# The last tanh of a recurrence writes to PSUM instead of SBUF, and VectorE's multiply with accumulation and its product for h read it there

## The chip, the cores and the metric

The kernel runs on one core of one Trainium2 chip. The metric is the device time of one execution in microseconds (us). Durations of single instructions are in nanoseconds (ns) where the trace gives them so. The engines are named as the profile names them: PE is TensorE's matmul, PEld its weight load, ACT is ScalarE, DVE is VectorE, POOL is GpSimd, SP is SyncE.

## The reference

The input is a graph of 2048 nodes with 128 features and an adjacency matrix. Four blocks follow each other, each on the layer-normalized features and with a residual addition: masked attention by cosine similarity, a gated mixture of 8 experts, additive graph attention, and at last a recurrence over the 2048 rows, one row at a time. The change lies in the recurrence alone. Cut to what is computed (U_f, V_f and b_f reach no output, since f_t is not used):

```python
xi, xg, xo = xt @ U_i + b_i, xt @ U_c + b_c, xt @ U_o + b_o
def step(carry, xs):                       # 2048 steps, h and c have 128 values
    h, c = carry
    i_t = sigmoid(xi_t + h @ V_i)
    g_t = tanh(xg_t + h @ V_c)
    o_t = sigmoid(xo_t + h @ V_o)
    c_new = h * c + i_t * g_t
    h_new = o_t * tanh(c_new)
    return (h_new, c_new), h_new
```

## The kernel before

The first three blocks and the layer normalizations take the first 469 us of the span. Then comes one loop over t = 0 to 2047, written out in full on each of PE, ACT and DVE; the order on each engine is the order of the code, and semaphores tie the engines together. There is one sequence, so every quantity of a step is a column of 128 partitions x 1 element: h, c and the gates are never larger than that. Each step runs as follows.

**PE.** After the wait on `h_ready` it makes nine matmuls of one column each, three for every gate (L498 or, for the very first, L478; L500; L502): h is given to it as two fp16 numbers, a rounded part `h_high` and a remainder `h_low`, and the weights are split likewise. The sums land in column t % 64 of one of PSUM's banks 0 to 5, where the gate's bias and input were put for 64 steps at a time. Then PE runs two or three matmuls whose results nobody reads (`keep_busy`, L460), and loads the first weights of the next step (L505).

**ACT.** Four activations: L664 is the sigmoid of gate i, to SBUF; L666 is the tanh of gate g, which it writes to column 0 of PSUM's bank 6 + t % 2; L668 is the sigmoid of gate o, to `OZ` in SBUF; and L672 is the tanh of c_new. L672 forms c_new on the way: its input is g (the PSUM column that L666 wrote, read three times over by a broadcast), its scale is the column `sig_i` and its bias the column `hc` = h * c, both pointers into SBUF. It writes tanh(c_new) three times, to columns 0, 2 and 4 of `TZ`; columns 1 and 3 hold a rounding constant.

**DVE.** L982 and L983 make two scaled copies of o in `OZ`. L987 waits on `parts_ready` until these two and L672 are done, and then multiplies the five columns of `TZ` with the five of `OZ`: the five products give h's rounded part, the sum of them h's remainder. It is recorded as two instructions, the multiply (CUSTOM_DVE_ANT_0) and the reading of the accumulator, and the second raises `h_ready`, for which PE waits. Behind it, L989 makes h itself in fp32 from column 4 of `TZ` and of `OZ`, L993 makes c from g in PSUM, and L996 makes h * c for the bias of the next step's L672 (the semaphore `cell_ready`).

`TZ` and `OZ` are both in `work`, a large tensor in SBUF whose parts change their use from block to block, and both are double by t % 2:

```python
TZ = region(SMALL + 24, 10, "p (q s) -> p q s", q=2)
OZ = region(SMALL + 36, 10, "p (q s) -> p q s", q=2)
```

Ahead of the loop DVE sets the constants with memsets (L975 to L977), the last of which raises `h_ready` for the first step. PE waits ahead of the loop for `ft_copied`, which ACT raises with the copies (L549) of the normalized and transposed rows out of the banks 6 and 7.

Of the kernel before, what the change touches and what calls it, by code (L numbers as in the profile page):

```python
# [27 lines left out]
ROUND_H = 1.5 * 2.0 ** 12  # L28
# [20 lines left out]
def build_program(nc, a, out):  # L49
# [4 lines left out]
    NCH = N // CH  # L54
# [10 lines left out]
    with ExitStack() as ctx:  # L65
# [3 lines left out]
        def sem(name):  # L69
            return ctx.enter_context(nc.semaphore(name))  # L70
# [48 lines left out]
        def region(at, words, pattern=None, **sizes):  # L119
            view = work[:, at:at + words]  # L120
            return view.rearrange(pattern, **sizes) if pattern else view
# [28 lines left out]
        SMALL = N  # L150
        c_, hc, sig_i = (region(SMALL + 2 * k, 2) for k in range(3))
        h_low = region(SMALL + 6, 1).bitcast(FP16)
        h_high = region(SMALL + 14, 6).bitcast(FP16).rearrange("p (q s) -> p q s", q=2)
        TZ = region(SMALL + 24, 10, "p (q s) -> p q s", q=2)
        OZ = region(SMALL + 36, 10, "p (q s) -> p q s", q=2)
        result = region(3 * N, N, "p (c t d) -> p c t d", c=NCH, t=TPC)
        mask_words = MASK[:, 0:3, :].rearrange("p t n -> p (t n)").bitcast(FP32)
# [7 lines left out]
        Vlow = mask_words[:, VH_AT:VH_AT + NGATE * P // 2].bitcast(FP16).rearrange("p (g d) -> p g d", g=NGATE)  # L165

        psum = ctx.enter_context(nc.psum_tensor("psum", [P, 8, CH], FP32))

        def bank(k):
            return psum[:, k, :]  # L170
# [20 lines left out]
        ft_transposed, ft_copied = sem("ft_transposed"), sem("ft_copied")  # L191
# [334 lines left out]
        def _(act):  # L526
# [134 lines left out]
            for t in range(N):  # L661
# [9 lines left out]
                    act.wait_ge(cell_ready, 2 * t + 2)  # L671
                    nc.scalar.activation(TZ[:, t % 2, 0:5:2], bank(6 + t % 2)[:, 0:1].to_broadcast([P, 3]), ACT.Tanh,  # L672
                                         bias=hc[:, q], scale=sig_i[:, q]).then_inc(parts_ready, 1)
# [3 lines left out]
        def _(dve):  # L677
            v = nc.vector
            chain = Chain(dve, dve_chain)
# [123 lines left out]
            s = g[0]  # L803
# [132 lines left out]
            s = g[1]  # L936
# [33 lines left out]

            layernorm(range(NT - TPC, NT))

            for part, value in ((TZ[:, :, 1:2], ROUND_H), (TZ[:, :, 3:4], ROUND_H), (OZ[:, :, 1:2], -1.0), (OZ[:, :, 3:4], 1.0),
                                (h_high[:, 0, 0:1], 0.0), (h_high[:, 1, 0:1], 0.0)):
                chain.step(v.memset(part, value))  # L975
            v.memset(hc[:, 0:1], 0.0).then_inc(cell_ready, 1)
            v.memset(h_low[:, 0:1], 0.0).then_inc(h_ready, 1)  # L977
            for t in range(N):
                q, r = slice(t % 2, t % 2 + 1), slice(1 - t % 2, 2 - t % 2)
                tz, oz, h = TZ[:, t % 2, :], OZ[:, t % 2, :], HH[:, t:t + 1]  # L980
                dve.wait_ge(o_ready, t + 1)
# [45 lines left out]
```

## Time and profile before

| | |
|---|---|
| median of 3 runs | 2797.67 us (2795.16 to 2800.89) |
| profiled execution | 2799.04 us, of which 2797.0 us are the span from the first to the last instruction |
| ahead of the recurrence, the recurrence, behind it | 469 us, 2320 us, 8 us |
| busy share of PE, DVE, ACT, POOL over the span | 84%, 66%, 52%, 2% |

The busy shares name no bound here: most of PE's busy time are the matmuls that nobody reads, and the work of a step is a chain that goes from engine to engine and back. The chain of work that ended last, and a single step of it in the timeline, say more.

### The profile page before, as it was taken

How to read it: one execution, taken by the hardware profiler on the slowest of the kernel's cores; microseconds unless marked ns; L12 is line 12 of the kernel's file. 1: busy time of each engine (PE TensorE's matmuls, PEld its weight loads, DVE VectorE, ACT ScalarE, POOL GpSimd, SP SyncE). 2: the span in 40 equal slices, each digit the busy share in tenths (PEclk: the TensorE clock that was granted, in tenths of full speed). 3: DMA queues.
4: the chain of work that ended last, by engine and by line, in shares of the span. 5: the costliest groups of instructions: out<-in, count | busy, mean ns of one | idle time of the engine just before them, and what ended most of it. 6: DMA issues, size and time to landing. Idle time of an engine off the chain costs nothing.

```text
span 2797.0 us, 80828 instructions
## 1 busy us (share of the span) xinstructions
PE 2337.2 (84%) x27238; PEld 1348.0 (48%) x27238; DVE 1848.7 (66%) x15056; ACT 1459.4 (52%) x8470; POOL 62.8 (2%) x54
## 2 busy tenths in 40 slices
PE   5989868888888888888888888888888888888887
PEld 4753356444444444444444444444444444444444
DVE  6575678666666666666666666666666666666666
ACT  5442235555555555555555555555555555555554
POOL 0021021000000000000000000000000000000000
PEclk8989889999999999999999999999999999999999
DMA  7010000000000000000000000000000000000000
GB/s 264 2 31 1 0 1 7 2 2 2 2 2 2 2 2 2 2 2 2 2 2 2 2 2 2 2 2 2 2 2 2 2 2 2 2 2 2 2 2 17
DMA packets 12744, 27.19 MB, mean 10 GB/s; under 512 B 1957, under 2 KB 9640, under 8 KB 10282
## 3 DMA queue, kind: packets, MB, share of 16 engines
q1 hardware_dynamic: 10266, 21.51, 2.2%
q8 instruction: 213, 3.49, 0.5%
q14 instruction: 201, 1.65, 0.2%
q10 hardware_dynamic: 2064, 0.55, 0.1%
HBM read 21.00 MB, written 1.05 MB: 8 GB/s over the span
## 4 chain that ended last, share of the span: by engine, by line
ACT 45%; PE 28%; DVE 15%; issue 10%; DMA 1%; SPq 0%; POOL 0%; DVEq 0%; ACTq 0%
ACT work L672 22%; ACT work L664 12%; PE psum L478 12%; DVE work L987 10%; ACT work L668 6%; ACT psum L666 4%; PE psum L502 3%; PE psum L344 3%; PE psum L406 2%; PE psum L500 2%; PE psum L460 2%; PE psum L357 2%; DVE work L908 1%; DMA work<-in_adj_dram 1%; DVE FT L946 1%
## 5 line engine op out<-in xcount | busy, mean ns | idle before, releaser
L460 PE MATMUL psum<-MASKT,identity_b 128*128 128x448 bf16 x6076 | 1478.6, 351 | 0.0
L500 PEld LDWEIGHTS psum<-work,MASK 128*128 128x128 f16 x6144 | 503.8, 96 | 852.2 <-issue 839.8
L664 ACT ACTIVATE work<-psum 128x1 f32<-128x1 f32 x2048 | 352.3, 172 | 1046.0 <-PE psum L502 1046.0
L672 ACT ACTIVATE work<-psum,work 128x3 f32<-128x3 f32 x2048 | 727.0, 355 | 0.0
L982 DVE TENSOR_SCALAR work<-work 128x1 f32<-128x1 f32 x2048 | 313.3, 153 | 546.0 <-ACT work L668 546.0
L502 PE MATMUL psum<-work,MASK 128*128 128x1 f16 x6144 | 641.9, 163 | 0.0
L500 PE MATMUL psum<-work,MASK 128*128 128x1 f16 x6144 | 641.9, 163 | 0.0
L478 PE MATMUL psum<-work,MASK 128*128 128x1 f16 x2048 | 333.8, 163 | 355.7 <-DVE work L987 353.9
L460 PEld LDWEIGHTS psum<-MASKT,identity_b 128*128 128x128 bf16 x6076 | 435.9, 96 | 184.6
L502 PEld LDWEIGHTS psum<-work,MASK 128*128 128x128 f16 x6144 | 502.6, 95 | 0.0
L498 PE MATMUL psum<-work,MASK 128*128 128x1 f16 x4096 | 488.4, 163 | 0.0
L987 DVE CUSTOM_DVE_ANT_0 work<-work 128x5 f16<-128x5 f32 x2048 | 342.0, 167 | 174.4
L993 DVE SCALAR_TENSOR_TENSOR work<-psum,work 128x1 f32<-128x1 f32 x2048 | 432.1, 211 | 0.0
L996 DVE TENSOR_TENSOR work<-work 128x1 f32<-128x1 f32 x2048 | 327.7, 160 | 71.3
L668 ACT ACTIVATE work<-psum 128x1 f32<-128x1 f32 x2048 | 353.0, 172 | 0.0
L498 PEld LDWEIGHTS psum<-work,MASK 128*128 128x128 f16 x4096 | 348.2, 96 | 0.0
L666 ACT ACTIVATE psum<-psum 128x1 f32<-128x1 f32 x2048 | 325.6, 159 | 0.0
L989 DVE TENSOR_TENSOR work<-work 128x1 f32<-128x1 f32 x2048 | 315.6, 154 | 0.0
L983 DVE TENSOR_SCALAR work<-work 128x1 f32<-128x1 f32 x2048 | 294.9, 144 | 0.0
L505 PEld LDWEIGHTS <-MASK 128*128 128x128 f16 x2048 | 208.1, 102 | 172.8 <-ACT FT L549 1.0
L987 DVE DVE_READ_ACCUMULATOR2_ANT work<- 128x1 f16 x2048 | 174.1, 85 | 0.0
L809 DVE SCALAR_TENSOR_TENSOR FT<-psum,MASKT 128x512 f32<-128x512 f32 x64 | 43.9, 691 | 46.4 <-PE psum L357 46.2
(153 smaller groups left out, 1350.2 us busy)
## 6 DMA issues: line engine op xcount, KB each, us to landing
work<-in_adj_dram SPq DMA_DIRECT2D x16, 1024.0 KB, 4.9
work<-in_L_ffn_Wd_dram SPq DMA_DIRECT2D x4, 512.0 KB, 6.8
out_dram<-work SPq DMA_DIRECT2D x4, 256.0 KB, 2.7
W<-in_L_ffn_W_dram ACTq DMA_DIRECT2D x1, 256.0 KB, 2.9
watt<-in_L_gnn_w_att_dram ACTq DMA_DIRECT2D x2, 64.0 KB, 6.0
work<-in_L_gnn_Wq_dram SPq DMA_DIRECT2D x1, 64.0 KB, 7.6
Wfc<-in_L_gnn_W_fc_dram ACTq DMA_DIRECT2D x1, 64.0 KB, 5.7
bfc<-in_L_gnn_b_fc_dram ACTq DMA_DIRECT2D x1, 64.0 KB, 5.8
```

The source lines that it names most:

```text
L460: nc.tensor.matmul(bank(b)[:, HALF:CH], identity_b[:], MASKT[:, part % NGATE, 0:CH - HALF], start=False, stop=False, skip_group_check=True)
L478: return pe.add_instruction(mybir.InstMatmult(name=nc.get_next_instruction_name(), engine=mybir.EngineType.PE, ins=[pe.lower_ap(moving), p ...
L498: nc.tensor.matmul(into, Vparts[:, gate, 1, :], h_high[:, q, 0:1], start=False, stop=False, skip_group_check=True)
L500: nc.tensor.matmul(into, Vparts[:, gate, 0, :], h_high[:, q, 0:1], start=False, stop=False, skip_group_check=True)
L502: nc.tensor.matmul(into, Vlow[:, gate, :], h_low[:, q:q + 1], start=False, stop=True, skip_group_check=True).then_inc(summed, 1)
L664: nc.scalar.activation(sig_i[:, q], bank(NGATE * k)[:, col:col + 1], ACT.Sigmoid, scale=1.0 / SCALE_G).then_inc(i_ready, 1)
L666: nc.scalar.activation(bank(6 + t % 2)[:, 0:1], bank(NGATE * k + 1)[:, col:col + 1], ACT.Tanh, scale=1.0 / SCALE_G).then_inc(cell_ready, 1)
L668: nc.scalar.activation(OZ[:, t % 2, 4:5], bank(NGATE * k + 2)[:, col:col + 1], ACT.Sigmoid, scale=1.0 / SCALE_G).then_inc(o_ready, 1)
L672: nc.scalar.activation(TZ[:, t % 2, 0:5:2], bank(6 + t % 2)[:, 0:1].to_broadcast([P, 3]), ACT.Tanh, bias=hc[:, q], scale=sig_i[:, q]).then ...
L987: v.tensor_tensor_reduce(h_high[:, 1 - t % 2, 0:5], tz, oz, 1.0, 0.0, ALU.mult, ALU.add, h_low[:, r]).then_inc(h_ready, 1)
L993: v.scalar_tensor_tensor(c_[:, q], bank(6 + t % 2)[:, 0:1], sig_i[:, q], hc[:, q], ALU.mult, ALU.add).then_inc(state_ready, 1)
L996: v.tensor_tensor(hc[:, r], h, c_[:, q], ALU.mult).then_inc(cell_ready, 1)
```

## The change

`TZ` becomes five columns (8 to 12) of PSUM's bank 6 and of bank 7. L672 therefore writes into the bank from which it reads g, and the multiply L987 and the product L989 take one input from PSUM and one from SBUF. The rounding constants in `TZ` are set later: since the banks 6 and 7 are still in use by the transposes, DVE waits for `ft_copied` first, and the memsets stand between the one that raises `cell_ready` and the one that raises `h_ready`. The recurrence's code is otherwise as it was; its DVE lines have numbers higher by 3 afterwards.

```diff
-        TZ = region(SMALL + 24, 10, "p (q s) -> p q s", q=2)
...
         psum = ctx.enter_context(nc.psum_tensor("psum", [P, 8, CH], FP32))
+        TZ = psum[:, 6:8, 8:13]
...
-            for part, value in ((TZ[:, :, 1:2], ROUND_H), (TZ[:, :, 3:4], ROUND_H), (OZ[:, :, 1:2], -1.0), (OZ[:, :, 3:4], 1.0),
+            for part, value in ((OZ[:, 0, 1:2], -1.0), (OZ[:, 1, 1:2], -1.0), (OZ[:, :, 3:4], 1.0),
                                 (h_high[:, 0, 0:1], 0.0), (h_high[:, 1, 0:1], 0.0)):
                 chain.step(v.memset(part, value))
             v.memset(hc[:, 0:1], 0.0).then_inc(cell_ready, 1)
+            dve.wait_ge(ft_copied, 4 * NCH)
+            chain.step(v.memset(TZ[:, 0, 1:4:2], ROUND_H))
+            chain.step(v.memset(TZ[:, 1, 1:4:2], ROUND_H))
             v.memset(h_low[:, 0:1], 0.0).then_inc(h_ready, 1)
             for t in range(N):
```

The instructions of DVE from the memsets ahead of the loop to the first product for h, before (a row is line, operation, output and inputs by tensor, shape, and the semaphores it waits for):

```order
366 L975 MEMSET work 128x2
367 L975 MEMSET work 128x2 [waits dve_chain] x3
368 L975 MEMSET work 128x1 [waits dve_chain] x2
369 L976 MEMSET work 128x1 [waits dve_chain]
370 L977 MEMSET work 128x1
371 L982 TENSOR_SCALAR work<-work 128x1 [waits o_ready]
372 L983 TENSOR_SCALAR work<-work 128x1
373 L987 ISA work<-work 128x5 [waits parts_ready]
374 L987 ISA work 128x1
375 L989 TENSOR_TENSOR work<-work 128x1
```

The same place of DVE in the changed kernel:

```order
369 L975 MEMSET work 128x1 [waits dve_chain] x2
370 L976 MEMSET work 128x1 [waits dve_chain]
371 L978 MEMSET psum 128x2 [waits ft_copied]
372 L979 MEMSET psum 128x2 [waits dve_chain]
373 L980 MEMSET work 128x1 [waits dve_chain]
374 L985 TENSOR_SCALAR work<-work 128x1 [waits o_ready]
375 L986 TENSOR_SCALAR work<-work 128x1
376 L990 ISA work<-psum,work 128x5 [waits parts_ready]
377 L990 ISA work 128x1
378 L992 TENSOR_TENSOR work<-psum,work 128x1
```

The memset that raises `h_ready` (L977, now L980) stands behind a wait on ACT's copies and two memsets to PSUM. In the loop the multiply and the product have the same places and waits as before, with one input from PSUM. On PE and ACT no instruction has moved; L672's output is PSUM.

## Rows read from the trace of the kernel before

**Rows 1.** The page's chain of work that ended last, share of the span by line.

```profile
ACT work L672 22%; ACT work L664 12%; PE psum L478 12%; DVE work L987 10%; ACT work L668 6%; ACT psum L666 4%; PE psum L502 3%; PE psum L344 3%; PE psum L406 2%; PE psum L500 2%; PE psum L460 2%; PE psum L357 2%; DVE work L908 1%; DMA work<-in_adj_dram 1%; DVE FT L946 1%
```

**Rows 2.** Timeline of one step: start us, us, engine, line, operation [idle before, releaser].

```profile
1500.36 0.16 DVE L996 TENSOR_TENSOR work<-work 128x1 f32<-128x1 f32 x1
...
1500.40 0.73 PE L460 MATMUL psum<-MASKT,identity_b 128*128 128x448 bf16 x3
1500.43 0.17 ACT L664 ACTIVATE work<-psum 128x1 f32<-128x1 f32 x1 [0.51 <-PE psum L502]
1500.50 0.16 ACT L666 ACTIVATE psum<-psum 128x1 f32<-128x1 f32 x1
1500.58 0.17 ACT L668 ACTIVATE work<-psum 128x1 f32<-128x1 f32 x1
1500.70 0.35 ACT L672 ACTIVATE work<-psum,work 128x3 f32<-128x3 f32 x1
...
1500.78 0.15 DVE L982 TENSOR_SCALAR work<-work 128x1 f32<-128x1 f32 x1 [0.27 <-ACT work L668]
1500.86 0.14 DVE L983 TENSOR_SCALAR work<-work 128x1 f32<-128x1 f32 x1
1501.08 0.17 DVE L987 CUSTOM_DVE_ANT_0 work<-work 128x5 f16<-128x5 f32 x1
1501.17 0.09 DVE L987 DVE_READ_ACCUMULATOR2_ANT work<- 128x1 f16 x1
...
1501.31 0.16 PE L478 MATMUL psum<-work,MASK 128*128 128x1 f16 x1 [0.18 <-DVE work L987]
...
1501.56 0.17 ACT L664 ACTIVATE work<-psum 128x1 f32<-128x1 f32 x1 [0.51 <-PE psum L502]
```

**Rows 3.** Timelines of the loop's beginning and end, same columns.

```profile
467.71 1.07 ACT L549 COPY FT<-psum 128x512 f32<-128x512 f32 x2 [1.15 <-PE psum L293]
468.02 0.06 DVE L977 MEMSET work<- 128x1 f16 x1
468.84 0.18 PE L478 MATMUL psum<-work,MASK 128*128 128x1 f16 x1 [0.73 <-ACT FT L549]
469.10 0.17 ACT L664 ACTIVATE work<-psum 128x1 f32<-128x1 f32 x1 [0.32 <-PE psum L502]
...
2789.03 0.17 ACT L664 ACTIVATE work<-psum 128x1 f32<-128x1 f32 x1 [0.51 <-PE psum L502]
```

**Rows 4.** Groups of ACT by line and shape: count | busy us, mean ns | idle before.

```profile
L672 ACT ACTIVATE work<-psum,work 128x3 f32<-128x3 f32 x2048 | 727.0, 355 | 0.0
L664 ACT ACTIVATE work<-psum 128x1 f32<-128x1 f32 x2048 | 352.3, 172 | 1046.0 <-PE psum L502 1046.0
L666 ACT ACTIVATE psum<-psum 128x1 f32<-128x1 f32 x2048 | 325.6, 159 | 0.0
L616 ACT ACTIVATE G<-psum,b 128x512 f32<-128x512 f32 x16 | 10.9, 684 | 15.9 <-PE psum L406 9.0 <-PE psum L380 4.9 <-POOL work L267 1.7
L570 ACT ACTIVATE work<-psum 128x1024 f32<-128x1024 f32 x4 | 4.1, 1023 | 8.7 <-PE psum L316 8.7
```

**Rows 5.** Groups of DVE by line and shape, same columns.

```profile
L993 DVE SCALAR_TENSOR_TENSOR work<-psum,work 128x1 f32<-128x1 f32 x2048 | 432.1, 211 | 0.0
...
L996 DVE TENSOR_TENSOR work<-work 128x1 f32<-128x1 f32 x2048 | 327.7, 160 | 71.3
...
L819 DVE TENSOR_SCALAR wrow<-empty 128x4 f32<-128x4 f32 x4 | 0.7, 170 | 0.1
...
L817 DVE TENSOR_TENSOR den<-psum,empty 128x4 f32<-128x4 f32 x4 | 0.7, 162 | 0.1
L916 DVE TENSOR_TENSOR s_shift<-s_src,s_max 128x4 f32<-128x4 f32 x4 | 0.6, 161 | 0.1
L816 DVE TENSOR_SCALAR empty<-psum 128x4 f32<-128x4 f32 x4 | 0.6, 155 | 1.9 <-PE psum L344 1.9
...
L975 DVE MEMSET work<- 128x2 f32 x4 | 0.2, 60 | 0.2
```

## The prediction

> **What bounds the kernel now.** I read the chain of work that ended last first. It shows which lines set the end: L672, L664, L478, L987, L668 and L666, all of them of the recurrence, hold 66% of the span between them, and L672 alone has 22% [rows 1]. Next I read the first and the last L664 of the loop: 469.10 and 2789.03, with 2047 periods between them, so (2789.03 − 469.10) / 2047 = 1.1333 us a step [rows 3]. So 2320 of the 2797.0 us are one step repeated, and what a change does to that one step counts 2048 times: 1 ns a step is 2.05 us. Against the median of 2797.67 us that is 0.073%; 0.2% is 5.6 us or 2.7 ns a step, and that is about what a measurement of this kernel can tell from no change.
>
> Then I read one step in the timeline [rows 2], from release to release. L664 starts at 1500.43 and L666 at 1500.50; L666 ends at 1500.66 and L672, which waits for it, starts at 1500.70. L672 ends at 1501.05 and L987 starts at 1501.08; the reading of its accumulator ends at 1501.26 and PE's first matmul starts at 1501.31; the next L664 starts at 1501.56. The pieces 0.27 + 0.38 + 0.23 + 0.25 make 1.13 us, the whole period, so this is a closed ring: no engine in it has time to spare that another one covers. The reader should see in these rows three works that are not in the ring, and how late they are:
> - L983 ends at 1501.00. L987 waits for it too, and the hand-overs in this step cost 0.03 to 0.04 us, so from L983 alone L987 could start at about 1501.03 or 1501.04. L672 may get faster by some 40 to 50 ns before L983 takes its place.
> - L996 ends at 1500.52 and is awaited by L672 at 1500.70: 0.14 us to spare after a hand-over of 0.04.
> - PE's last idle matmul ends at 1501.13, 0.18 us ahead of the matmul that waits for h.
>
> **The change, part by part.**
>
> *L672 writes to PSUM.* The trace has no activation with two pointers that writes to PSUM, but it has two of the smallest size side by side, both read from PSUM: L664 to SBUF takes 172 ns and L666 to PSUM 159 ns [rows 4]. They differ in the output by 13 ns, and in the function too (sigmoid and tanh). L672 is a tanh like L666, so if the 13 ns belonged to the function, L672 would have them already. To decide that I take L672 apart. One pointer costs this: L570 has no pointer and 1024 elements, 1023 ns; from L664's 172 ns for one element that is 851 / 1023 = 0.832 ns an element, so 512 elements without a pointer would be 172 + 511 × 0.832 = 597 ns; L616, with 512 elements and one pointer, takes 684, so the pointer costs 87 ns. L672 is then 172 + 2 × 0.832 + 2 × 87 = 348 ns from a base of 172, and 335 from a base of 159; it takes 355 [rows 4]. That is nearer to the base of 172, so tanh to SBUF seems to cost what sigmoid to SBUF costs, and the 13 ns are the output's. I take −13 ns; the bounds are 0 (the function) and −20 (the whole gap of 355 to 335).
>
> By the Trainium skill's page "ScalarE: Activation LUTs", section "Step-by-step: what each stage is for", PSUM is the lower-latency destination for ScalarE; by that the difference of 13 ns in [rows 4] would be the output's too, and the sum stays as it is.
>
> L672's end is followed by L987's start, and the slack against L983 is 40 to 50 ns, so all 13 ns reach L987.
>
> *L987 reads one of its two inputs from PSUM.* The trace has no such multiply. The nearest row has the same form, two tensors of which one is in PSUM, an output in SBUF, and a start that waited: L817, 128x4, 162 ns. With both inputs in SBUF, L916, 128x4, takes 161 ns [rows 5]. I take +1 ns. The bound above is from L993 against L996: 211 − 160 = +51 ns for an operation of one element with a PSUM input, although L993 has a pointer scalar as well, which may be all of it. The bound below is from L816 against L819, a single input of four elements: 155 from PSUM and 170 from SBUF, −15 ns [rows 5]. I stay by L817, since its other input, as L987's, still comes from SBUF. Whatever L987 gains or loses goes to PE whole, since the accumulator's reading follows the multiply and PE waits for that.
>
> *L989 reads PSUM.* It, L993 and L996 stand behind L987 on DVE and lead to the next L672, with 0.14 us to spare; even 51 ns more are covered there, and I cost it at nothing. Without that cover each ns would count 2048 times.
>
> *The memsets ahead of the loop.* So far PE's first matmul waits for ACT's last copy, which ends at 468.78, and starts at 468.84, while the memset that raises `h_ready` was done at 468.08 [rows 3]. Now three memsets of 60 ns [rows 5] stand between that copy and PE, with hand-overs of 0.03 to 0.04 us ahead of each and the 0.05 that PE took in [rows 2]: 3 × 0.06 + 3 × 0.035 + 0.05 = 0.34 us after the copy, where 0.06 stood: +0.28 us, once. Nothing waits behind them but this first step. Of the memsets that were there, five are left in place of six; they end far ahead of the copy either way.
>
> *Sum.* −13 + 1 = −12 ns a step, × 2048 = −24.6 us; +0.3 us at the start; together −24.3. The profiled execution has a span of 2797.0 and takes 2799.04 us, so 2.0 lie around the span, and −24.3 gives 2774.7 for it. It lay 1.4 us above the median of the runs, so I predict 2773.4 us, 0.9% less than 2797.67.
>
> **The rivals.**
>
> *A. Reading PSUM costs VectorE more than ScalarE gains.* The place is L987, on the ring; the mechanism is a longer access for a multiply that takes a tensor from PSUM. It decides from 13 ns on, where the gain is used up. The price at the bound is +51: −13 + 51 = +38 ns a step, +77.8 us, 2875.8 us with the 0.3 of the start. For it: L993 is the one PSUM reader in the loop and DVE's longest instruction there, and L987's custom multiply has no row with PSUM in the trace. Against it: L817 and L916, 1 ns apart, and L816, which is even shorter from PSUM [rows 5].
>
> The Trainium skill's page "VectorE: DVE Perf Modes", in the section on the TRN2 errata, gives VectorE a fixed cost of 58 cycles from SBUF and of 120 from PSUM at 0.96 GHz. By it the estimate for L987 is +65 ns, and the sum would be +52 ns a step, about +107 us or 2905 us. L817 and L916 do not agree with such a surcharge for two-tensor operations.
>
> *B. The 13 ns are tanh's.* Then the change does not do what it says: L672 stays at 355, L987 costs +1, and the time is 2797.67 + 2.0 + 0.3 = 2800.0 us, the same within 0.2%. For it: no two activations in the trace differ in the output alone. Against it: L672's own sum above, though its 348 and 335 both miss 355.
>
> *C. Reading PSUM is shorter for L987 too*, by the 15 ns of L816: −28 ns a step, −57.3 + 0.3, 2740.7 us. For it: one row of a single input. Against it: OZ stays in SBUF, and L817 shows no gain with one input there.
>
> *D. A small surcharge*, 5 to 13 ns on L987: −16.1 to +0.3 us, 2781.6 to 2798.0 us. For it: the custom multiply is not the operation of L817, and L672 reads and writes one bank, for which the trace has no row.
>
> **How the numbers follow.** The forecast (L672 by 8 to 18 ns shorter, L987 within some ns of its 167) has 0.62; A 0.13, B 0.12, C 0.07, D 0.06. The likeliest case's own range is 2762 to 2782 us. The range of 2750 to 2803 takes in D and B, with 3 us for the spread of the runs above B; it leaves out C and A, 0.20. Faster by over 0.2%: the forecast, C and nearly all of D, 0.74; within 0.2%: B, 0.12; slower: A and the end of D, 0.14.
>
> **What the profile of the changed kernel would show.** L672's mean is 342 ns if the output has the 13 ns, and 355 under B. L987 is 167 or 168 ns; under A it is over 180, under C near 152. The distance from L672's start to L987's start falls from 0.38 to 0.37 us, and the period from the first to the last L664 from 1.1333 to 1.1213 us. L989 may change by anything without a trace in the period. The first L664 moves from 469.10 to 469.4. I would be wrong if L672 got shorter and the period did not follow, that is, if another release ends L987's wait: then the row of L983 would end last ahead of it.

## The result and the profile after

The changed kernel takes 2736.63 us (median of 3 runs, 2736.49 to 2737.8) where the kernel before took 2797.67; the ratio is 0.9782 with a 95% interval of 0.9767 to 0.9798. It is faster, as forecast, but by 61.0 us and not by 24.3, and so outside the range of 2750 to 2803. The profiled execution has a span of 2735.7 us.

The chain of work that ended last, by line, on the page of the changed kernel:

```profile
ACT psum L672 20%; ACT work L664 12%; PE psum L478 12%; DVE work L990 10%; ACT work L668 6%; ACT psum L666 4%; PE psum L502 3%; PE psum L344 3%; PE psum L500 2%; PE psum L460 2%; PE psum L406 2%; PE psum L357 2%; DVE work L908 1%; DMA work<-in_adj_dram 1%; DVE FT L946 1%
```

It is the ring of [rows 1] still (L990 is the former L987), and of its lines only L672 has lost more than it should from a shorter span: 22% of 2797.0 are some 615 us, 20% of 2735.7 some 547. One step in the timeline of the changed kernel, to set beside [rows 2]:

```profile
1499.95 0.17 ACT L664 ACTIVATE work<-psum 128x1 f32<-128x1 f32 x1 [0.51 <-PE psum L502]
1500.02 0.16 ACT L666 ACTIVATE psum<-psum 128x1 f32<-128x1 f32 x1
...
1500.22 0.33 ACT L672 ACTIVATE psum<-psum,work 128x3 f32<-128x3 f32 x1
...
1500.37 0.14 DVE L986 TENSOR_SCALAR work<-work 128x1 f32<-128x1 f32 x1
1500.58 0.17 DVE L990 CUSTOM_DVE_ANT_0 work<-psum,work 128x5 f16<-128x5 f32 x1
1500.66 0.09 DVE L990 DVE_READ_ACCUMULATOR2_ANT work<- 128x1 f16 x1
...
1500.80 0.16 PE L478 MATMUL psum<-work,MASK 128*128 128x1 f16 x1 [0.15 <-DVE work L990]
...
1501.05 0.17 ACT L664 ACTIVATE work<-psum 128x1 f32<-128x1 f32 x1 [0.51 <-PE psum L502]
```

The pieces from release to release are 0.27 (L664 to L672), 0.36 (L672 to L990), 0.22 to 0.23 (L990 to PE) and 0.25 (PE to L664). Before, they were 0.27, 0.38, 0.23 and 0.25: the second one alone has changed by more than the view's hundredth. L986, the former L983, ends at 1500.51 and L990 starts at 1500.58, so 0.07 us are left where there were 0.08. Over all steps the mean is 57 ns where it was 85; with the hand-over of 0.03 to 0.04 us that the prediction allows, some 0.02 us of slack remain.

The first and the last L664 of the loop and what released the first step, in the timeline of the changed kernel:

```profile
465.79 1.07 ACT L549 COPY FT<-psum 128x512 f32<-128x512 f32 x2 [1.15 <-PE psum L293]
...
467.31 0.16 PE L478 MATMUL psum<-work,MASK 128*128 128x1 f16 x1 [1.12 <-DVE work L980]
...
467.56 0.17 ACT L664 ACTIVATE work<-psum 128x1 f32<-128x1 f32 x1 [0.70 <-PE psum L502]
...
2727.78 0.17 ACT L664 ACTIVATE work<-psum 128x1 f32<-128x1 f32 x1 [0.51 <-PE psum L502]
```

The period is (2727.78 − 467.56) / 2047 = 1.1042 us, against 1.1333 in [rows 3]: 29.2 ns a step, × 2047 = 59.7 us, nearly all of the 61.0. Ahead of the loop, PE's first matmul now comes 0.45 us after the last copy (467.31 − 466.86) where it came 0.06 after it. Between them are the three memsets, in the view of DVE:

```profile
466.93 0.06 DVE L978 MEMSET psum<- 128x2 f32 x1 [0.92 <-ACT FT L549]
467.07 0.06 DVE L979 MEMSET psum<- 128x2 f32 x1
467.20 0.06 DVE L980 MEMSET work<- 128x1 f16 x1
```

The rest of the stage ahead of the loop is work that the change does not touch, and its length differs from run to run: the first L664 lay between 462.2 and 474.5 us in the kernels below. So the experiments are compared by the period and by durations, and not by total times.

The groups of ACT and DVE on the page of the changed kernel, to set beside [rows 4, 5]:

```profile
L664 ACT ACTIVATE work<-psum 128x1 f32<-128x1 f32 x2048 | 350.7, 171 | 1045.3 <-PE psum L502 1045.3
...
L672 ACT ACTIVATE psum<-psum,work 128x3 f32<-128x3 f32 x2048 | 668.4, 326 | 0.0
...
L996 DVE SCALAR_TENSOR_TENSOR work<-psum,work 128x1 f32<-128x1 f32 x2048 | 427.0, 208 | 0.0
L990 DVE CUSTOM_DVE_ANT_0 work<-psum,work 128x5 f16<-128x5 f32 x2048 | 342.5, 167 | 117.3
...
L666 ACT ACTIVATE psum<-psum 128x1 f32<-128x1 f32 x2048 | 325.1, 159 | 0.0
L992 DVE TENSOR_TENSOR work<-psum,work 128x1 f32<-128x1 f32 x2048 | 315.8, 154 | 0.0
```

The multiply and the product for h before, which [rows 5] do not show:

```profile
L987 DVE CUSTOM_DVE_ANT_0 work<-work 128x5 f16<-128x5 f32 x2048 | 342.0, 167 | 174.4
L989 DVE TENSOR_TENSOR work<-work 128x1 f32<-128x1 f32 x2048 | 315.6, 154 | 0.0
```

L672 falls from 727.0 to 668.4 us of busy time, that is from 355.0 to 326.4 ns each: 28.6 ns. The multiply takes 342.5 / 2048 = 167.2 ns; it took 342.0 / 2048 = 167.0 with both inputs in SBUF. The product for h (L992, the former L989) takes 154 ns as before. So reading PSUM costs VectorE next to nothing in these two instructions, and the gain in the loop is ScalarE's. The question left is why the output's place is worth 28.6 ns to L672, when L664 and L666 differ by 13.

### The profile page after: what moved, and what is told of

Its sections match the earlier page's. It is cut to its first block, busy times and chain, and to the rows that moved or that the text cites. A ratio compares the mean times of both kernels' runs of the same rounds, so it can differ in the third digit from the quotient of the medians.

```text
span 2735.7 us, 80829 instructions
## 1 busy us (share of the span) xinstructions
PE 2330.6 (85%) x27238; PEld 1346.7 (49%) x27238; DVE 1836.7 (67%) x15057; ACT 1400.9 (51%) x8470; POOL 62.7 (2%) x54
## 4 chain that ended last, share of the span: by engine, by line
ACT 44%; PE 28%; DVE 15%; issue 10%; DMA 1%; SPq 0%; POOL 0%; DVEq 0%; ACTq 0%
ACT psum L672 20%; ACT work L664 12%; PE psum L478 12%; DVE work L990 10%; ACT work L668 6%; ACT psum L666 4%; PE psum L502 3%; PE psum L344 3%; PE psum L500 2%; PE psum L460 2%; PE psum L406 2%; PE psum L357 2%; DVE work L908 1%; DMA work<-in_adj_dram 1%; DVE FT L946 1%
## 5 line engine op out<-in xcount | busy, mean ns | idle before, releaser
L664 ACT ACTIVATE work<-psum 128x1 f32<-128x1 f32 x2048 | 350.7, 171 | 1045.3 <-PE psum L502 1045.3
L985 DVE TENSOR_SCALAR work<-work 128x1 f32<-128x1 f32 x2048 | 314.7, 154 | 555.0 <-ACT work L668 555.0
L672 ACT ACTIVATE psum<-psum,work 128x3 f32<-128x3 f32 x2048 | 668.4, 326 | 0.0
L990 DVE CUSTOM_DVE_ANT_0 work<-psum,work 128x5 f16<-128x5 f32 x2048 | 342.5, 167 | 117.3
L999 DVE TENSOR_TENSOR work<-work 128x1 f32<-128x1 f32 x2048 | 325.9, 159 | 71.1
L668 ACT ACTIVATE work<-psum 128x1 f32<-128x1 f32 x2048 | 350.9, 171 | 0.0
L666 ACT ACTIVATE psum<-psum 128x1 f32<-128x1 f32 x2048 | 325.1, 159 | 0.0
L992 DVE TENSOR_TENSOR work<-psum,work 128x1 f32<-128x1 f32 x2048 | 315.8, 154 | 0.0
L986 DVE TENSOR_SCALAR work<-work 128x1 f32<-128x1 f32 x2048 | 294.7, 144 | 0.0
L990 DVE DVE_READ_ACCUMULATOR2_ANT work<- 128x1 f16 x2048 | 175.1, 85 | 0.0
```

The lines of the kernel that those rows point to most:

```text
L664: nc.scalar.activation(sig_i[:, q], bank(NGATE * k)[:, col:col + 1], ACT.Sigmoid, scale=1.0 / SCALE_G).then_inc(i_ready, 1)
L666: nc.scalar.activation(bank(6 + t % 2)[:, 0:1], bank(NGATE * k + 1)[:, col:col + 1], ACT.Tanh, scale=1.0 / SCALE_G).then_inc(cell_ready, 1)
L668: nc.scalar.activation(OZ[:, t % 2, 4:5], bank(NGATE * k + 2)[:, col:col + 1], ACT.Sigmoid, scale=1.0 / SCALE_G).then_inc(o_ready, 1)
L990: v.tensor_tensor_reduce(h_high[:, 1 - t % 2, 0:5], tz, oz, 1.0, 0.0, ALU.mult, ALU.add, h_low[:, r]).then_inc(h_ready, 1)
L999: v.tensor_tensor(hc[:, r], h, c_[:, q], ALU.mult).then_inc(cell_ready, 1)
```

## The experiments

Four theories on the 15.6 ns between 13 and 28.6: T1, each further element costs more in SBUF than in PSUM; T2, the price of the output grows with L672's pointers; T3, the functions differ, so that L664 (sigmoid) against L666 (tanh) shows too little; T4, L672's write meets DVE's traffic in SBUF. T5, that output and pointers lie too close together in SBUF, came later. Each of the kernels below ran once, with a profile.

**Which function.** `e1_swap`, on the kernel before:

```diff
-  activation(sig_i[:, q], ..., ACT.Sigmoid, scale=1.0 / SCALE_G)             # L664
+  activation(sig_i[:, q], ..., ACT.Tanh, scale=1.0 / SCALE_G)
-  activation(bank(6 + t % 2)[:, 0:1], ..., ACT.Tanh, scale=1.0 / SCALE_G)    # L666
+  activation(bank(6 + t % 2)[:, 0:1], ..., ACT.Sigmoid, scale=1.0 / SCALE_G)
```

> The kernel before with the functions of two activations exchanged: L664 is a tanh that writes to SBUF, L666 a sigmoid that writes to PSUM; the gates i and g therefore get each other's function, and the values are others. Theory T3, the functions differ and hide part of the output's price (tanh is about 16 ns longer than sigmoid): L664 goes from 172 to 188 ns and L666 from 159 to 143. Theories T1 (each further element written to SBUF costs more than one written to PSUM), T2 (the pointers cost more when the output is in SBUF) and T4 (L672 meets DVE's writes in SBUF): L664 stays at 172 and L666 at 159. Rival B of the prediction (the 13 ns are tanh's): L664 159, L666 172. The period stays near 1133 ns under T1, T2 and T4.

Measured, groups of ACT by line and shape in this run:

```profile
L664 ACT ACTIVATE work<-psum 128x1 f32<-128x1 f32 x2048 | 351.7, 172 | 1046.0 <-PE psum L502 1046.0
L666 ACT ACTIVATE psum<-psum 128x1 f32<-128x1 f32 x2048 | 325.6, 159 | 0.0
L668 ACT ACTIVATE work<-psum 128x1 f32<-128x1 f32 x2048 | 352.1, 172 | 0.0
```

The durations stay with the output and do not go with the function. Nor do they go with the place in the step: L664 comes after a wait and L666 right behind another activation, but L668, which also comes right behind one and writes to SBUF, takes 172 ns as L664 does. T3 falls, and so does rival B of the prediction: the 13 ns are the output's.

**How many elements, and in which columns.** `e4_sbuf_onecol` and `e5_psum_onecol`, the same edit of L672 on the kernel before and on the changed one; the two other columns are set ahead of the loop, by one memset more in the first run and by two in the second:

```diff
-  activation(TZ[:, t % 2, 0:5:2], bank(6 + t % 2)[:, 0:1].to_broadcast([P, 3]), ACT.Tanh, ...)
+  activation(TZ[:, t % 2, 4:5], bank(6 + t % 2)[:, 0:1], ACT.Tanh, ...)
```

> The kernel before, but L672 writes one column of TZ (the last) in place of three; the two others are set once ahead of the loop, so h's two fp16 parts are wrong. Theory T1: two further elements to SBUF cost 8 ns more each than the 0.8 ns of the larger activations, so L672 falls from 355 to 337 ns and the period from 1133 to 1115. T2, T3 and T4: L672 falls by 2 x 0.83 ns alone, to 353, period 1131.

> The changed kernel with the same edit: L672 writes one column of TZ in PSUM in place of three. All theories: L672 falls from 326 by 2 x 0.83 ns to 325, the period from 1104 to 1102. Beside the run of one column to SBUF it gives the output's price for a single element: 13 ns by T1, 28 by T2, T3 and T4.

L672 in the groups of ACT, first of one column to SBUF:

```profile
L672 ACT ACTIVATE work<-psum,work 128x1 f32<-128x1 f32 x2048 | 719.5, 351 | 0.0
```

and of one column to PSUM:

```profile
L672 ACT ACTIVATE psum<-psum,work 128x1 f32<-128x1 f32 x2048 | 663.8, 324 | 11.0
```

Two elements fewer save 3.7 ns in SBUF (355.0 − 351.3) and 2.3 in PSUM (326.4 − 324.1). With a single element the output's place is still worth 351.3 − 324.1 = 27.2 ns. T1 explains 1.4 of the 15.6 ns and falls as the cause. The period was 1.1300 us in the first. In the second it was 1.1092, *longer* than the changed kernel's 1.1042 although L672 was shorter; that is taken up below.

`e6_sbuf_dense`, on the kernel before:

```diff
-  activation(TZ[:, t % 2, 0:5:2], ...)
+  activation(TZ[:, t % 2, 2:5], ...)
```

> The kernel before, but L672 writes the neighbouring columns 2, 3 and 4 of TZ in place of 0, 2 and 4, so that the rounding constant is overwritten and h's parts are wrong. If it is the step of two elements that SBUF pays for (a form of T1): L672 falls from 355 to about 339 ns and the period to 1117. T1 as written, T2, T3 and T4: 355 and 1133.

```profile
L672 ACT ACTIVATE work<-psum,work 128x3 f32<-128x3 f32 x2048 | 727.6, 355 | 0.0
```

L672 in the groups of this run is unchanged, and so is the period (1.1333): the step between the columns costs nothing.

**Whether DVE is in the way.** `e14_dve_later`, on the kernel before:

```diff
   dve.wait_ge(o_ready, t + 1)
+  dve.wait_ge(parts_ready, 3 * t + 1)
   v.tensor_scalar(oz[:, 0:1], oz[:, 4:5], SCALE_H, None, ALU.mult)...
```

> The kernel before with one wait more: DVE's L982 and L983 start only when L672 is done, so that L672 has no DVE work beside it. Nothing of the computation changes. Theory T4 (L672's write to SBUF is slowed by 16 ns by the traffic of L982 and L983 there): L672 falls from 355 to about 339 ns. T2 (the pointers): it stays at 355. In either case the period grows by the moved work, some 0.15 to 0.3 us a step.

```profile
L672 ACT ACTIVATE work<-psum,work 128x3 f32<-128x3 f32 x2048 | 726.8, 355 | 2.8
```

and in its timelines of DVE and ACT (L983 is here the code's L982):

```profile
1499.90 0.16 DVE L997 TENSOR_TENSOR work<-work 128x1 f32<-128x1 f32 x1
1500.24 0.35 ACT L672 ACTIVATE work<-psum,work 128x3 f32<-128x3 f32 x1
1500.70 0.15 DVE L983 TENSOR_SCALAR work<-work 128x1 f32<-128x1 f32 x1 [0.64 <-ACT work L672]
```

L672 keeps its 355 ns with no DVE work beside it. T4 falls. The period grew by 0.338 us to 1.471, more than the 0.15 to 0.3 expected; beside the moved work, TensorE's granted clock was 0.82 in the mean over the loop, between its two levels, where it was 1.00 in the kernel before, and 142 steps were longer than the others by some 0.2 us, so the period is not compared.

**Where in SBUF.** `e18_sbuf_far`, on the kernel before:

```diff
-  TZ = region(SMALL + 24, 10, "p (q s) -> p q s", q=2)
+  TZ = region(5 * N, 10, "p (q s) -> p q s", q=2)
```

> The kernel before with TZ in another part of SBUF, 30 kB per partition away from the columns to which L672's two pointers lead; nothing else changes. If pointers and output disturb each other by lying close together in SBUF (T5), L672 falls from 355 to about 343 ns and the period to 1121. If SBUF as the output is what costs, wherever it lies (T2): 355 and 1133.

```profile
L672 ACT ACTIVATE work<-psum,work 128x3 f32<-128x3 f32 x2048 | 727.0, 355 | 0.0
```

The busy time is that of the kernel before to the tenth, and the period is 1.1333 as there. T5 falls.

**How many pointers.** Three pairs of runs, of which each has the same edit on the kernel before and on the changed one; with the two kernels themselves they make a table of two outputs by four sets of pointers.

```diff
-  bias=hc[:, q], scale=sig_i[:, q]
+  scale=0.5                # e2_sbuf_noptr, e3_psum_noptr
+  scale=sig_i[:, q]        # e8_sbuf_scaleptr, e9_psum_scaleptr
+  bias=hc[:, q]            # e10_sbuf_biasptr, e20_psum_biasptr
```

> The kernel before, but L672 takes a constant scale and no bias in place of its two pointers, so that c is not formed and the values are others. Theory T2 (the output's price grows with the pointers: 13 ns without any): L672 174 ns, and 161 in the sister run with the output in PSUM. A fixed price of the output of this instruction, whatever its pointers: 28 ns between the two sisters. Under either the ring is then held by L983: the distance from L983's end to L987's start falls from 85 to about 35 ns, and the period from 1133 to about 1083.

> The changed kernel with the same edit (constant scale, no bias). T2: L672 161 ns, 13 under the sister run with the output in SBUF. Fixed price: 146 ns or less, 28 under it. The period about 1083, as in the sister run, since L983 holds the ring in both.

> The kernel before, but L672 keeps the pointer of its scale and loses that of its bias, so that c is not formed rightly. T2 with a price per pointer (28.6 - 13 = 16 ns for two, 8 for one): a pointer costs (355 - 174) / 2 = 91 ns with the output in SBUF and (326 - 161) / 2 = 83 in PSUM, and L672 takes 265 ns here. If the first pointer costs the extra 16 alone: 273. If L672 meets DVE's work in SBUF (T4): not fixed by this run.

> The changed kernel, but L672 keeps the pointer of its scale and loses that of its bias, so that c is not formed rightly. With the output in SBUF the runs gave 174, 265 and 355 ns for none, one and two pointers, 90.5 each; with it in PSUM 158 and 326 for none and two. T2 with an equal share: 158 + 84 = 242 ns, 22 under the run with SBUF. If one of the two pointers alone is cheaper: 249 or 236.

> The kernel before, but L672 keeps the pointer of its bias and has a constant for its scale, so that c is not formed rightly. The run with the scale's pointer alone gave 264.6 ns, midway between none (174.1) and both (355.0): the same 264.6 here.

> The changed kernel with the same edit. With the output in PSUM the scale's pointer alone cost 80.0 ns (157.8 to 237.8) and the bias's on top of it 88.6 (to 326.4). If it is the scale's pointer that is cheaper with the output in PSUM: 157.8 + 88.6 = 246 ns. If it is the first pointer, whichever it is: 238.

L672 in the groups of ACT, without pointers to SBUF and to PSUM:

```profile
L672 ACT ACTIVATE work<-psum 128x3 f32<-128x3 f32 x2048 | 356.6, 174 | 0.0
```

```profile
L672 ACT ACTIVATE psum<-psum 128x3 f32<-128x3 f32 x2048 | 323.1, 158 | 0.0
```

With the scale's pointer, to SBUF and to PSUM:

```profile
L672 ACT ACTIVATE work<-psum,work 128x3 f32<-128x3 f32 x2048 | 541.8, 265 | 0.0
```

```profile
L672 ACT ACTIVATE psum<-psum,work 128x3 f32<-128x3 f32 x2048 | 487.1, 238 | 0.0
```

With the bias's pointer, to SBUF and to PSUM:

```profile
L672 ACT ACTIVATE work<-psum,work 128x3 f32<-128x3 f32 x2048 | 541.7, 264 | 0.0
```

```profile
L672 ACT ACTIVATE psum<-psum,work 128x3 f32<-128x3 f32 x2048 | 486.9, 238 | 0.0
```

Busy time by 2048, in ns:

| L672 | to SBUF | to PSUM | difference |
|---|---|---|---|
| no pointer | 174.1 | 157.8 | 16.3 |
| scale's pointer | 264.6 | 237.8 | 26.8 |
| bias's pointer | 264.5 | 237.7 | 26.8 |
| both | 355.0 | 326.4 | 28.6 |

To SBUF every pointer costs the same, 90.5 ns for the first and 90.4 for the second. To PSUM the first costs 80.0, whichever it is, and the second 88.6. So the output's price is 16.3 ns for three elements without a pointer, 10.5 more with a first pointer and 1.8 more with a second. L664 and L666, of one element and without a pointer, differ by 13, so of the 15.6 ns 3.3 go with the elements, counted without pointers, and 12.3 with the pointers. T2 is right in that the pointers make most of the rest of the gain, and wrong in its equal shares.

The runs without pointers show the next bound too. L672, the two works of DVE and the multiply in the timelines of `e2_sbuf_noptr`:

```profile
1499.89 0.17 ACT L672 ACTIVATE work<-psum 128x3 f32<-128x3 f32 x1
1499.98 0.15 DVE L982 TENSOR_SCALAR work<-work 128x1 f32<-128x1 f32 x1 [0.27 <-ACT work L668]
1500.05 0.14 DVE L983 TENSOR_SCALAR work<-work 128x1 f32<-128x1 f32 x1
1500.22 0.17 DVE L987 CUSTOM_DVE_ANT_0 work<-work 128x5 f16<-128x5 f32 x1
```

L983 ends at 1500.19 and L987 starts 0.03 later, while L672 was done at 1500.06: L983 holds the ring. The same 34 ns lie between L983's end and L987's start in the mean of each of the four runs with one pointer and the two with none, and all six have periods of 1.080 to 1.083 us, although L672 lies anywhere between 158 and 265 ns in them. From the changed kernel's 1.104 a still shorter L672 could therefore give some 21 to 24 ns more.

**Which bank.** `e19_other_bank`, on the changed kernel:

```diff
+  if t: act.wait_ge(state_ready, 2 * t)                       # ahead of L666
-  activation(TZ[:, t % 2, 0:5:2], bank(6 + t % 2)[:, 0:1]...
+  activation(TZ[:, 1 - t % 2, 0:5:2], bank(6 + t % 2)[:, 0:1]...
-  tz, oz, h = TZ[:, t % 2, :], OZ[:, t % 2, :], HH[:, t:t + 1]
+  tz, oz, h = TZ[:, 1 - t % 2, :], OZ[:, t % 2, :], HH[:, t:t + 1]
```

> The changed kernel with TZ's two halves exchanged, so that L672 reads g from one of the banks 6 and 7 and writes to the other; L666 gets one wait more to keep the banks apart in time. If a write into the bank that is read is cheaper or dearer, L672 moves from 326 ns, back to 342 (13 ns of gain alone) if the same bank is what makes the rest of the gain. T2: it stays at 326. The period is 1104 or, by the wait, a little more.

The tanh is L674 in this run's groups of ACT:

```profile
L674 ACT ACTIVATE psum<-psum,work 128x3 f32<-128x3 f32 x2048 | 668.3, 326 | 1.4
```

It takes 326 ns from one bank to the other as within one. The bank has no part in it.

The period of this run was 1.1088 us, more than the changed kernel's 1.1042: 48 of the 2047 steps took 1.309 us on average, the others 1.1040, so the added wait is not what costs in each step. In the long steps ACT starts late at L668, L670 or L674. At L668, the former L666, it waits for nothing that the profile shows ("issue"), in the groups of ACT:

```profile
L668 ACT ACTIVATE psum<-psum 128x1 f32<-128x1 f32 x2048 | 325.1, 159 | 2.8 <-issue 2.8
```

Such pauses of DVE are what the next run is about.

**The long steps.** In `e5_psum_onecol`, 127 of the 2047 steps, every 16th, took 1243 ns on average and the others 1100. That run had two memsets more ahead of the loop. `e16_two_memsets` adds these alone to the changed kernel:

```diff
   dve.wait_ge(ft_copied, 4 * NCH)
+  chain.step(v.memset(TZ[:, 0, 0:3:2], 0.0))
+  chain.step(v.memset(TZ[:, 1, 0:3:2], 0.0))
   chain.step(v.memset(TZ[:, 0, 1:4:2], ROUND_H))
```

> The changed kernel with two memsets more ahead of the loop, and no other change. In the run of one column to PSUM, which had these two as well, every 16th step was 141 ns longer, because DVE's L998 (the code's L996) started 274 ns late there. If the place of DVE's instructions in its program decides where such a pause falls: the same here, steps of 1104 and every 16th of about 1245, 1113 in the mean, about 18 us more than the changed kernel. If the single column brought it: 1104 throughout and no difference but 0.2 us.

DVE in the timeline of this run, around such a step:

```profile
1516.23 0.15 DVE L994 TENSOR_TENSOR work<-psum,work 128x1 f32<-128x1 f32 x1
1516.30 0.21 DVE L998 SCALAR_TENSOR_TENSOR work<-psum,work 128x1 f32<-128x1 f32 x1
...
1517.34 0.15 DVE L994 TENSOR_TENSOR work<-psum,work 128x1 f32<-128x1 f32 x1
1517.68 0.22 DVE L998 SCALAR_TENSOR_TENSOR work<-psum,work 128x1 f32<-128x1 f32 x1 [0.19 <-issue]
1517.94 0.16 DVE L1001 TENSOR_TENSOR work<-work 128x1 f32<-128x1 f32 x1
...
1518.49 0.17 DVE L992 CUSTOM_DVE_ANT_0 work<-psum,work 128x5 f16<-128x5 f32 x1 [0.19 <-ACT psum L672]
```

L998 starts 0.34 us after L994 where 0.07 is usual, and waits for nothing that the profile shows. L1001 follows 0.27 late, its 0.14 us of slack are used up, and the next L672 starts late by the rest. The view of the line L998 counts 128 such waits, 25.1 us in all:

```profile
  issue: 25.1, 128
```

128 is 2048 / 16. The period is 1.1126 us in the mean and 1.1039 without the long steps. From the first to the last L664 that is 17.2 us more than in the changed kernel (18.6 by the total times, which include the stage ahead of the loop): as expected if the place of DVE's instructions in its program decides where the pause falls.

## Why the prediction was wrong, and where it was right

**L672 writes to PSUM.** This is the term that failed: −13 ns with bounds of 0 and −20, measured −28.6. Two parts of its reasoning stood. The 13 ns are the output's and not tanh's (`e1_swap`), and the base to SBUF is 172 ns for one element (174.1 for three without a pointer). What failed is that the difference of two activations *without* pointers was carried to one *with* two, as if the pointers' price were the same whatever the output; the lower bound of −20 came from the same assumption, and the trace of before had no pointer activation that writes to PSUM. The runs showed 16.3 + 10.5 + 1.8 in place of the 13. The price of a pointer to SBUF, 87 ns in the prediction, measured 90.5; that is why its own sum for L672, 348 ns, fell 7 short of the 355. The sum with the measured term, −28.6 × 2048 = −58.6 us, + 0.2 × 2048 = +0.4 for the multiply and +0.4 for the start, gives 2739.9 us, within 3.3 us of the measured median.

The Trainium skill's page "ScalarE: Activation LUTs" names PSUM as the lower-latency destination (section "Step-by-step: what each stage is for") and an addition of about 93 ns for each pointer (section "What ACT_TABLE_LOAD costs"). The first agrees with every pair of the table; the second agrees with the column to SBUF, 90.5, and less with the first pointer to PSUM, 80.0.

**L987 reads PSUM.** +1 ns predicted, +0.2 measured (167.0 to 167.2), and L989 was 154 ns in both: L817 against L916 was the right row [rows 5]. Rivals A, C and D fall with this one number. The time came out near that of rival C, 2740.7 us, but by a longer gain of ScalarE and not by a shorter read of VectorE: its mechanism is as wrong as the others'. The Trainium skill's page "VectorE: DVE Perf Modes", section on the TRN2 errata, would have had, by the prediction's estimate, +65 ns here; for these two-tensor operations the trace does not agree.

**L672's gain reaches L987 whole, and the ring passes it on.** Right. The piece from L672's start to the multiply's shortened by 27.9 ns in the mean of all steps (386.9 to 359.0), L672 by 28.6 and the period by 29.2, and L983 did not take L672's place. That the slack is real, and where it ends, `e2_sbuf_noptr` showed.

**The memsets ahead of the loop.** +0.28 us predicted, +0.39 measured: the three memsets started 0.13 to 0.14 us apart and not 0.095. The first L664, forecast at 469.4, still came at 467.56, because the copy ahead of the memsets ended 1.92 us earlier, in the stage that the change does not touch: some 1.5 of the 61.3 us between the two spans are no effect of the change. What the prediction did not see is that the *number* of instructions there matters: two more cost 17.2 us in the loop (`e16_two_memsets`).

**The range** left out what was below 2750 us as rival C alone, 0.07. It should have been wider below for the term with no row: an activation with pointers and an output in PSUM.

## What to carry to other kernels

In a loop that is one closed ring of small instructions, move the output of a ScalarE activation to PSUM where the next reader is VectorE with its other input in SBUF: here it gave 13 to 29 ns an instruction and cost the two readers next to nothing. When a price is taken from the difference of two rows, check that they share the operands that cost most; a difference between activations without pointers said too little of one with two. In a program that is written out in full, look every time at the longest period as well as the mean: two more instructions ahead of the loop brought a pause into every 16th step of the ring here, and one more wait in each step did the like on another engine.

## What was not expected of the hardware

The pointer's price depends on the output. A first pointer costs 90.5 ns when the result goes to SBUF and 80.0 when it goes to PSUM, a second one 90.4 and 88.6. Why, and why the first and not the second, the runs do not say.

DVE paused once in 16 steps at one instruction, by 0.27 us, in the two kernels with two memsets more. A step has eight of DVE's instructions with its waits, so this is once in 128 of them. The traces of two runs made for other questions bear the 128 out. `e14_dve_later` has nine of DVE's instructions a step, and eight of the nine are late 16 times each, 1152 = 9 × 128 instructions apart; counted from the start of the program the late one has the same place there as in the two kernels with the memsets, 39 behind a multiple of 128. In `e19_other_bank` ACT has five instructions a step with its waits, and three of the five are late 16 times each, 640 = 5 × 128 apart, L668 by 0.27 us.

In the kernel after, that place of DVE falls on L985, which waits 0.27 us for L668 anyhow, and in the kernel before on L983, right behind such a wait; neither starts late in any step. So the pause may lie hidden in that wait; that fits, but no trace shows it there. That the pause is the engine getting its next instructions fits the profile's word "issue" and the dependence on place, but it is an argument and not shown.
